# Expert layers on two 64-row halves of TensorE, their results added to two sets of rows

### What does this kernel compute?

```python
h2 = _layernorm(x, ln2_g, ln2_b)
t = h2.reshape(-1, d)                         # 1088 x 192
logits = t @ gate_w.T + gate_b                # 8 experts
top_val, top_idx = jax.lax.top_k(logits, 2)
score = jax.nn.softmax(top_val, axis=-1)
cw = jnp.zeros((T, E), t.dtype).at[jnp.arange(T)[:, None], top_idx].add(score)
out = jnp.zeros_like(t)
for e in range(8):
    he = jax.nn.gelu(t @ w1[e].T + b1[e], approximate=False)   # 192 -> 768
    ye = he @ w2[e].T + b2[e]                                  # 768 -> 192
    out = out + cw[:, e:e + 1] * ye
return x + out.reshape(b, n, d)
...
h = _layernorm(h + ...)                       # last step, then the output
```

### What was edited?

The array is used as two halves of 64 rows throughout the tile loop. The gathered rows are stored with 256 columns (features 0 to 191 and then 0 to 63 again, before: 128 to 191 again), and are transposed in three pieces by two halves of the tile, so that partitions 0 to 63 hold one third of the features and partitions 64 to 127 the next. Each half of the array then forms every other block of hidden values from three contractions of 64, and the second layer contracts each hidden block as two halves into two banks, which VectorE adds up while scaling. The second layer's weights are copied per tile into a fixed buffer (`w2_now`) by VectorE. The tile loop of TensorE is written out instead of using a loop instruction. There are two sets of result rows in memory: even tiles add to one, which starts as x plus the biases, odd tiles to the other, which starts as zeros; each add waits for the one before it in its own set. Both are loaded at the end and VectorE sums them.

```diff
--- before.py
+++ after.py
@@ -43,7 +43,9 @@
 EXPERTS, HIDDEN, TOPK = 8, 768, 2
 HT = HIDDEN // P
 REST = DIM - P
-W1_COLS = HIDDEN + HIDDEN // 2 + HT
+W1_HALF = HIDDEN // 2
+W1_COLS = 3 * W1_HALF + HT
+THIRDS = DIM // REST
 TT = -(-TOKENS // P)
 TPAD = TT * P
 TC = 3 * P
@@ -1159,7 +1161,7 @@
 
         act.wait_ge(normed, c + 1)
         full = min((c + 1) * 3, SHARE_T)
-        for to, cols in ((slice(0, DIM), slice(0, DIM)), (slice(DIM, 2 * P), slice(P, DIM))):
+        for to, cols in ((slice(0, DIM), slice(0, DIM)), (slice(DIM, DIM + REST), slice(0, REST))):
             act.dma_start(W["rows_n"][c * TC:full * P, to].rearrange("(t p) e -> p t e", p=P),
                           W["normed"][:, c * 3:full, cols]).then_inc(W["rows_stored"], 16)
             if c == NC - 1:
...
@@ -1260,8 +1262,8 @@
     S = lambda n: sem(f"moe_{n}")
     w1, normed = W["w1_buf"], W["normed"]
     w2 = W["w2_buf"]
-    rowin = sb("rowin", [P, 4, 2 * P])
-    rowT = sb("rowT", [P, 2, 2, P])
+    rowin = sb("rowin", [P, 4, DIM + REST])
+    rowT = sb("rowT", [P, 2, THIRDS, P])
     w1_now = sb("w1_now", [P, 2, W1_COLS])
     hT = W["z"].rearrange("p t e -> p (t e)")[:, 0:2 * HIDDEN].rearrange("p (r n) -> p r n", r=2)
     y = sb("y", [P, 4, DIM])
@@ -1308,12 +1310,17 @@
     row_in, x_tr, rowT_done, w1_set, h_mm, g_done, y_mm, y_done = (
         [S(f"row_in{i}") for i in range(4)], S("x_tr"), S("rowT"), S("w1_set"), S("h_mm"), S("g_done"),
         S("y_mm"), S("y"))
-    marked, found, rows_known, base_stored, added = S("marked"), S("found"), S("rows_known"), S("base_stored"), S("added")
+    marked, found, rows_known, base_stored = S("marked"), S("found"), S("rows_known"), S("base_stored")
+    added = [S(f"added{half}") for half in range(2)]
+    other = W["tT_all"].rearrange("p a n -> p (a n)")[:, 0:TT * DIM].rearrange("p (t e) -> p t e", e=DIM)
     back_in = [S(f"back_in{c}") for c in range(NC)]
     cw_set, cw_tr, cwT_done, b2_mm, biased = S("cw_set"), S("cw_tr"), S("cwT"), S("b2_mm"), S("biased")
     stat, powed, final, out_done = S("stat"), S("pow"), S("final"), S("out")
     STORED = 16 * (2 * NC + 2)
     AHEAD = 5
+    ROW_HALVES, ROW_BANKS, HIDDEN_BANK, Y_BANKS = (slice(0, REST), slice(REST, P)), (0, 1), 2, (6, 7)
+    y_first, w2_set = S("y_first"), S("w2_set")
+    w2_now = W["q_all"]
     BIAS_BANK = (6, 7, 0, 5, 4)
     U = 4
 
@@ -1346,18 +1353,24 @@
             return slice(c * TC, full * P), slice(c * 3, full)
 
         sp.wait_ge(W["fills_set"], 1)
-        sp.dma_start(acc[TOKENS:TOKENS + P, :], W["zeros"]).then_inc(base_stored, 16)
+        sp.dma_start(sums[0][TOKENS:TOKENS + P, :], W["zeros"]).then_inc(base_stored, 16)
+        rest = (TOKENS + P) % P
+        sp.dma_start(sums[1][0:TOKENS + P - rest, :].rearrange("(t p) e -> p t e", p=P),
+                     W["zeros"][:, None, :].to_broadcast([P, TT, DIM])).then_inc(base_stored, 16)
+        sp.dma_start(sums[1][TOKENS + P - rest:TOKENS + P, :], W["zeros"][0:rest, :]).then_inc(base_stored, 16)
         for c in range(NC):
             sp.wait_ge(biased, 3 * (c + 1))
             rows, tiles_of = by_chunks(c)
-            sp.dma_start(acc[rows, :].rearrange("(t p) e -> p t e", p=P), x_all[:, tiles_of, :]).then_inc(base_stored, 16)
-        sp.dma_start(acc[SHARE_T * P:TOKENS, :], x_all[0:TAIL, SHARE_T, :]).then_inc(base_stored, 16)
-
-        sp.wait_ge(added, 16 * MT)
-        for c in range(NC):
-            rows, tiles_of = by_chunks(c)
-            sp.dma_start(x_all[:, tiles_of, :], acc[rows, :].rearrange("(t p) e -> p t e", p=P)).then_inc(back_in[c], 16)
-        sp.dma_start(x_all[0:TAIL, SHARE_T, :], acc[SHARE_T * P:TOKENS, :]).then_inc(back_in[NC - 1], 16)
+            sp.dma_start(sums[0][rows, :].rearrange("(t p) e -> p t e", p=P), x_all[:, tiles_of, :]).then_inc(base_stored, 16)
+        sp.dma_start(sums[0][SHARE_T * P:TOKENS, :], x_all[0:TAIL, SHARE_T, :]).then_inc(base_stored, 16)
+
+        for half, to in enumerate((x_all, other)):
+            sp.wait_ge(added[half], 16 * MT // 2)
+            for c in range(NC):
+                rows, tiles_of = by_chunks(c)
+                sp.dma_start(to[:, tiles_of, :], sums[half][rows, :].rearrange("(t p) e -> p t e", p=P)
+                             ).then_inc(back_in[c], 16)
+            sp.dma_start(to[0:TAIL, SHARE_T, :], sums[half][SHARE_T * P:TOKENS, :]).then_inc(back_in[NC - 1], 16)
         flat = out.rearrange("b s e -> (b s) e")
         for c in range(NC):
             sp.wait_ge(final, c + 1)
@@ -1381,11 +1394,10 @@
             pool.wait_ge(y_done, i + 1)
             if i == 0:
                 pool.wait_ge(rows_known, 2)
-                pool.wait_ge(base_stored, 16 * (NC + 2))
-            else:
-                pool.wait_ge(added, 16 * i)
-            pool.indirect_dma_start(out=acc, out_offset=bass.IndirectOffsetOnAxis(ap=target[:, i, None], axis=0),
-                                    in_=y[:, i % 4, :], in_offset=None, compute_op=ALU.add).then_inc(added, 16)
+                pool.wait_ge(base_stored, 16 * (NC + 4))
+            at_least(pool, added[i % 2], 16 * (i // 2))
+            pool.indirect_dma_start(out=sums[i % 2], out_offset=bass.IndirectOffsetOnAxis(ap=target[:, i, None], axis=0),
+                                    in_=y[:, i % 4, :], in_offset=None, compute_op=ALU.add).then_inc(added[i % 2], 16)
 
         for i in range(MT + AHEAD):
             if i < MT:
@@ -1425,43 +1437,48 @@
         last.then_inc(found, 1)
         busy_work(pe, W, psum[:, 3, :], 2)
         pe.wait_ge(biased, TT)
-        pe.wait_ge(w2_in, 16 * EXPERTS // 2)
         pe.wait_ge(slot_done, 2)
 
         def row_transposes(i, j):
             pe.wait_ge(row_in[j], i // 4 * 16 + 16)
-            at_least(pe, rowT_done, 2 * i)
-            pe.transpose(psum[:, 0, 0:P], rowin[:, j, 0:P], W["identity"])
-            last = pe.transpose(psum[:, 0, P:2 * P], rowin[:, j, P:2 * P], W["identity"])
+            at_least(pe, rowT_done, THIRDS * i)
+            for third in range(THIRDS):
+                for rows, bank in zip(ROW_HALVES, ROW_BANKS):
+                    last = pe.transpose(psum[:, bank, third * REST:(third + 1) * REST],
+                                        rowin[rows, j, third * REST:third * REST + P], W["identity"][rows, rows])
             last.then_inc(x_tr, 1)
 
         def hidden(i, j):
-            pe.wait_ge(rowT_done, 2 * (i + 1))
+            pe.wait_ge(rowT_done, THIRDS * (i + 1))
             pe.wait_ge(w1_set, i + 1)
             at_least(pe, g_done, 2 * (i - 1))
-            def block_of(m):
-                return psum[:, 1 + j % 2 * 2 + m % 2, m // 2 * P:(m // 2 + 1) * P]
-
+            for n in range(HT // 2):
+                for third in range(THIRDS):
+                    at = third * W1_HALF + n * P
+                    for half, rows in enumerate(ROW_HALVES):
+                        last = pe.matmul(psum[:, HIDDEN_BANK + j % 2 * 2 + half, n * P:(n + 1) * P],
+                                         w1_now[rows, j % 2, at:at + P], rowT[rows, j % 2, third, :],
+                                         start=(n == 0 and third == 0),
+                                         stop=(n == HT // 2 - 1 and third == THIRDS - 1))
+            last.then_inc(h_mm, 1)
+
+        def results(i, j):
+            pe.wait_ge(g_done, 2 * (i + 1))
+            pe.wait_ge(w2_set, i + 1)
+            at_least(pe, y_done, i)
             for m in range(HT):
-                pe.matmul(block_of(m), w1_now[:, j % 2, m * P:(m + 1) * P], rowT[:, j % 2, 0, :], start=(m < 2), stop=False)
-            for m in range(HT):
-                part = slice(m % 2 * REST, (m % 2 + 1) * REST)
-                last = pe.matmul(block_of(m), w1_now[part, j % 2, HIDDEN + m // 2 * P:HIDDEN + (m // 2 + 1) * P],
-                                 rowT[part, j % 2, 1, :], start=False, stop=(m >= HT - 2))
-                if m >= HT - 2:
-                    last.then_inc(h_mm, 1)
-
-        def results(i, j):
-            e = expert_of(i, mybir.EngineType.PE)
-            pe.wait_ge(g_done, 2 * (i + 1))
-            at_least(pe, y_done, i - 1)
-            for m in range(HT):
-                last = pe.matmul(psum[:, 6 + j % 2, 0:DIM], hT[:, j % 2, m * P:(m + 1) * P],
-                                 w2[:, bass.ds(e, 1), m, :].rearrange("p a n -> p (a n)"),
-                                 start=(m == 0), stop=(m == HT - 1))
+                for rows, bank in zip(ROW_HALVES, Y_BANKS):
+                    last = pe.matmul(psum[:, bank, 0:DIM], hT[rows, j % 2, m * P:(m + 1) * P],
+                                     w2_now[rows, j % 2, m * DIM:(m + 1) * DIM], start=(m == 0), stop=(m == HT - 1))
             last.then_inc(y_mm, 1)
 
-        by_tiles(pe, [(0, row_transposes), (1, hidden), (2, results)])
+        for n in range(MT + 2):
+            if n < MT:
+                row_transposes(n, n % 4)
+            if 1 <= n <= MT:
+                hidden(n - 1, (n - 1) % 4)
+            if n >= 2:
```

(60 more changed lines are left out.)

### What did one profiled run look like?

The page is one execution under the profiler, slowest core; times in us unless marked ns, Lnnn a source line. Parts: engine busy times, 40 slices in busy tenths (PEclk is TensorE's granted clock), DMA queues, the critical chain, the costliest instruction groups (busy, mean ns, idle before and its releaser), DMA issues. The chain is left out here.

```text
span 838.8 us, 16677 instructions
## 1 busy us (share of the span) xinstructions
PE 728.9 (87%) x5753; PEld 633.0 (75%) x5754; DVE 504.8 (60%) x1007; ACT 435.2 (52%) x840; POOL 421.2 (50%) x375
## 2 busy tenths in 40 slices
PE   4999999999999803778889888999899989999990
PEld 4888888888888603778879878776467677999990
DVE  3888888888888711455555556597758773222222
ACT  1787887877877811434444444333263322555540
POOL 3666666666666433477777777000300212565642
PEclk9999999999999955789999999999899966999995
DMA  9855549955798369465555555300000583223323
GB/s 223 239 141 145 151 122 248 242 159 151 193 244 260 130 131 238 148 170 150 151 145 148 148 150 156 94 2 2 1 1 4 230 260 101 45 45 55 45 29 89
DMA packets 76107, 112.92 MB, mean 135 GB/s; under 512 B 8696, under 2 KB 55709, under 8 KB 75677
## 3 DMA queue, kind: packets, MB, share of 16 engines
q1 hardware_dynamic: 58846, 75.03, 32.5%
q0 software_dynamic: 14336, 35.40, 16.6%
q10 hardware_dynamic: 2880, 1.90, 0.7%
HBM read 90.99 MB, written 21.32 MB: 134 GB/s over the span
## 5 line engine op out<-in xcount | busy, mean ns | idle before, releaser
L590 PE MATMUL psum<-power,tT 128*128 128x192 f32 x864 | 163.5, 349 | 63.9 <-DVE tT L717 63.7
L590 PEld LDWEIGHTS psum<-power,tT 128*128 128x128 f32 x864 | 151.7, 204 | 72.8 <-issue 42.6
L531 POOL DMA_INDIRECT rows<-power_table,rank_row x144 | 145.3, 1009 | 67.3 <-issue 54.2
L325 PE MATMUL ps<-dft,fold 112*112 112x97 f32 x1536 | 167.2, 263 | 11.4 <-POOL fold L292 11.4
L325 PEld LDWEIGHTS ps<-dft,fold 112*112 112x112 f32 x1536 | 166.4, 180 | 11.6 <-issue 11.0
L717 DVE SCALAR_TENSOR_TENSOR tT<-rows,swaps,scaled 128x384 f32<-128x384 f32 x144 | 82.7, 617 | 119.6 <-ACT scaled L645 119.5
L645 ACT ACTIVATE scaled<-rows,swaps 128x384 f32<-128x384 f32 x144 | 80.5, 607 | 137.8 <-DMA rows<-power_table,rank_row 137.8
L299 POOL TENSOR_TENSOR ss<-uv 97x388 f32<-97x388 f32 x96 | 82.2, 878 | 96.8 <-ACT uv L365 96.8
L397 DVE TENSOR_TENSOR folded<-ps,far 112x388 f32<-112x388 f32 x192 | 98.5, 554 | 45.2 <-ACT far L353 45.2
L292 POOL TENSOR_TENSOR fold<-img 112x896 f32<-112x896 f32 x48 | 103.3, 2153 | 14.8 <-DMA img<-in_x 9.8
L414 DVE TENSOR_TENSOR uv<-ps,odd 97x388 f32<-97x388 f32 x192 | 97.9, 551 | 2.6 <-ACT odd L358 2.6
(11 more groups left out here) (176 smaller groups left out, 921.9 us busy)
## 6 DMA issues: line engine op xcount, KB each, us to landing
img<-in_x SPq DMA_DIRECT2D x48, 784.0 KB, 5.2
power_table<-power SPq DMA_DIRECT2D x16, 576.0 KB
power<-in_w_tok SPq DMA_DIRECT2D x3, 1728.0 KB, 10.3
power<-in_w SPq DMA_DIRECT2D x8, 579.0 KB, 7.8
power<-in_w SPq DMA_DIRECT2D x4, 1152.0 KB, 10.7
rows<-power_table,rank_row POOLq DMA_INDIRECT x144, 3.1
power_table<-power SPq DMA_DIRECT2D x1, 1200.0 KB
power_table<-power SPq DMA_DIRECT2D x1, 1072.0 KB, 14.3
```

What stands on the lines that cost most here:

```text
L325: last = pe.matmul(ps1[0:HALF, j % 2, i, col:col + FREQ], fold[:, j // UPG % FOLD_RING, part, x0:x0 + HALF], dft[:, part * FREQ:(part + 1) ...
L531: pool.indirect_dma_start(out=rows[:, j % RING, half, :], out_offset=None, in_=table[0:RECORDS if j % CHUNKS < PLAIN else RECORDS + P * (L ...
L590: last = pe.matmul(ps[:, q % 2, 0:DIM], points[:, j % SWAPPED, c, s].rearrange("p h b -> p (h b)"), wt[:, c, s, chunk, :], start=(chunk == ...
```

### What were the times without the change?

| what | value |
| --- | --- |
| time, median of 3 runs | 841.28 us (838.41 to 847.24) |
| the profiled execution, from the first to the last instruction (no other time of it is recorded) | 838.8 us |
| PE (TensorE matmul) busy | 728.9 us, 87% |
| DVE (VectorE) busy | 504.8 us, 60% |
| ACT (ScalarE) busy | 435.2 us, 52% |
| POOL (GpSimd) busy | 421.2 us, 50% |
| share of the chain that ended last: DMA, of it `result_rows<-moe_y,moe_target` | 10%, 9% |

### Did it help?

Run time went down by 0.72%.

The changed kernel takes 833.66 us (median of 10 runs, 829.57 to 837.53) against 839.93 us beside it: ratio 0.9928, 95% interval 0.9904 to 0.9952, so about 6 us faster.

A forecast was written before the change was run, and what follows sets the result against it. The prediction took TensorE (4.57 us per tile) as the limit, with the serial adds (4.30 us) just behind. Its terms, -6.5 - 3.5 + 1.2, gave about -9 us on 841.28: 832 us, range 824 to 845.

The forecast's parts named there:

- the passage between 128-row and 64-row products: In TensorE's tile loop: switching between full and half height can shrink, some 0.2 us of the 0.87 us half-height group.
- 2.0 us for the first layer: TensorE, per tile: 36 half-height records at 0.055 us each for the first layer of the experts, 2.0 us.
- 2.0 for the second: TensorE, per tile: 24 half-height records at 0.0825 us each for the second layer, 2.0 us.
- 0.3 for the transposes: TensorE, per tile: six transposes take 0.3 us of the expected 4.3 us.
- the strongest way to the other side: TensorE: half-height records keep 0.0725 us, 5.2 us per tile, kernel near 853 us; slower by over 1% given 0.14.
- the serial adds: Adds to result rows, one every 4.30 us: would become the limit once TensorE's tile went below that.
- the last two adds: End of the tile loop: with two sets of rows they overlap instead of queueing, about 3.5 us gained.
- VectorE's second copy: After the last product: VectorE's second copy of the result costs about 0.5 us.
- the final sum: After the reload at the end: summing the two sets of rows costs about 0.7 us more.
- TensorE's share: Tile loop: TensorE needs 4.3 us per tile against 4.57, 6.5 us gained over 24 tiles.

### Why was the prediction right in its time and wrong in its parts?

The prediction was 832 us; measured are 833.66, against 839.93 beside it.

**The main cause.** The kernel before had two limits in the tile loop within 0.06 us of each other: TensorE, 4.57 us per tile, and the adds to memory, each waiting for the landing of the one before it, 4.51 us per tile once TensorE no longer held them. Only the two parts of the change together move the end. With the half-height products and one set of rows the kernel took 838.37 us (ratio 0.9986, interval 0.9958 to 1.0015): TensorE ended 4.8 us sooner, and the last add began no sooner (118.9 us after the source rows were known, against 118.6). With two sets of rows and the products as before it took 841.43 us (ratio 0.9995, 0.9965 to 1.0025): the adds were free, and TensorE needed 4.57 us as before. Both together: 833.66 us, ratio 0.9928 (0.9904 to 0.9952), and one add every 4.15 us.

**What TensorE gained.** The prediction said that what shrinks is the passage between 128-row and 64-row products, not the products. That held. It put the passage there and back at 0.2 us, and reckoned a tile from its records, 2.0 us for the first layer, 2.0 for the second and 0.3 for the transposes, 4.3 in all. Measured are 0.39 us for the passage and 2.06 + 1.96 + 0.18 = 4.20 for the tile: the records were priced right, the transposes too high. The trace of the kernel before shows why 0.2 was half of the passage. The last record at full height and the first pair of half-height records (start us, us, line):

```profile
720.63 0.28 PE L1446 MATMUL psum<-moe_rowT,moe_w_now 128*128 128x128 f32 x1
720.84 0.38 PE L1449 MATMUL psum<-moe_rowT,moe_w_now 64*128 64x128 f32 x2
```

By the starts in the trace, records at full height begin 0.112 us apart, and half-height records start in pairs, also 0.112 apart. At the passage to half height the first pair starts after 0.205 and the second 0.214 after it, instead of 0.112 each; at the passage back the first record at full height starts 0.207 after the last pair, where 0.112 would do, and the next after 0.267 instead of 0.163. The four excesses add up to 0.39 us; the prediction had looked only at the time of the half-height group. The products themselves cost the same at either height: two half-height records take 2 x 2.06/36 = 0.114 us for 128 columns and 2 x 1.96/24 = 0.163 for 192, one full-height record 0.112 and 0.163. Bringing one passage back in the changed kernel, with the second layer at full height, gave 4.54 us per tile and took the gain away (839.32 us, ratio 0.9995, 0.9967 to 1.0023); two more passages per tile in the kernel before, by the order of the same products alone, gave 5.36 us per tile and 860.39 us (one run). The Trainium skill, "TensorEngine Tiling (Array Packing)", section Key Properties, states that a change of the tiling mode drains the engine. These traces agree in that such a change costs time, 0.39 us for a passage there and back; what the engine does in that time they do not show.

**What the strongest way to the other side was.** It had half-height records keep their mean of 0.0725 us in the kernel before, which gave 5.2 us per tile and some 853 us. They did not: without passages they take 2.06/36 = 0.057 us. The mean had the passage in it. (Its 2.2 us for the second layer does not follow from that mean either; by columns, 24 records would take 2.6.)

**The worth of the second set.** The prediction said that the serial adds would become the limit as soon as TensorE went below their 4.30 us, and then priced the second set at 3.5 us for the last two adds alone. The first half was right and the price was the wrong kind of term: by itself the set is worth nothing that these runs can tell from noise, and beside the half-height products it makes all of the gain (838.37 us without it, 833.66 with it). A rhythm taken from the last two adds (4.30 us) is also not the one that serial adds hold: with landings of 3.46 to 4.63 us they came 4.51 us apart.

**Where the rest went.** At 0.37 us per tile, 24 tiles give 8.9 us; the stretch from the source rows to the end of normalising got 4.1 shorter. TensorE's end came 5.8 us sooner: its first hidden layer ran at half the granted clock (3.69 us instead of 2.06, 1.6 lost), and its last results waited 1.05 us for VectorE, since each tile now takes both result banks. The last add started 2.2 us sooner after that, net of VectorE's second copy (0.45 us). The end behind it got 3.8 us longer, where the prediction had about 0.7 for the final sum: the last add landed in 5.35 us instead of 3.44, with the reload of the first set beside it, and 11.8 us instead of 9.9 passed from its landing to the end of normalising, with three sums of 0.77, 0.65 and 0.68 us on VectorE in the chain. With the reload held back until both sets were complete the last add landed in 3.52 us, and the same time stood behind it: 17.2 us from the last add's start to the end of normalising either way. In hundredths, 5.75 + 2.17 - 3.80 = 4.12 us.

**What was luck.** The prediction's sum for this stretch was -6.5 for TensorE, -3.5 for the last two adds and +1.2 for the second copy and the final sum, -8.8 us in all; the stretch gave -4.1. TensorE's share was near (-5.8), because a tile gained more than reckoned and the start and the last tile took some of it back. The end was the term mis-sized most, +0.7 against +3.8. That the time came out within 2 us of the forecast is owed to some 2 us of the gain that lie outside the stretch and that the prediction did not have, and to the kernel before, which took 839.93 us beside the changed one and not the 841.28 from which the sum was taken.

**What stays open.** The stretch that was changed accounts for 4.1 us in the two profiled executions; the medians differ by 6.3, with an interval of some 4 to 8 us. About 0.5 us of the difference lies before the first or after the last instruction: the time is longer than the profiled span by 2.3 us in the kernel before and by 1.8 in the changed one (medians of 29 and 10 executions). The rest may lie ahead of the tile loop, where TensorE and VectorE work through the same instructions in both kernels. From the start of the last matmul of the stage that makes the tokens (L590, in the changed kernel L592) to the source rows, the three profiled executions with the products as before took 168.4 to 169.8 us, the four with half-height products 163.3 to 165.6; TensorE's granted clock between 590 and 620 us was 0.89 in each of the three and 0.94 to 1.00 in the four. Seven executions do not tell whether that comes with the change. The two kernels with half-height products whose stretch did not get shorter (132.4 and 132.3 us, against 131.9) took 0.9986 and 0.9995 of the time of the kernel before; by these, what lies outside the stretch is worth some 1 to 2 us, with intervals of about 2.4 us either way.

### What carries over to other kernels?

When two limits of a loop lie within a few per cent of each other, price each part of a change against the other limit, held by itself: here neither part alone gave a gain clear of noise. Count the passages between 128-row and 64-row products in TensorE's order, as they cost more than the products' height does; put products of one height together, or cut all of them to that height. Splitting a serial chain of accumulating transfers into two sets frees the loop and lengthens the end (by 3.8 us here), so price the second reload and the sum before counting the gain.

### What did the runs show of the hardware that was not expected?

- The granted clock at the start of the tile loop differed between executions of the same instructions. In the changed kernel it was 1.00 in the window of the first transposes, 0.55 (mostly the lower of the two levels, 1.2 GHz) in the 3.8 us after it, and 1.00 again from 707.2 us; in the run with the reload held back, at the same place of the program, it was 1.00 throughout. Windows (us, busy us of PE, PEld, DVE, ACT, POOL, clock), the changed kernel:

```profile
701.30:703.40 2.10, 0.74 (x14) 0.65 (x16) 0.00 (x0) 1.16 (x3) 1.70 (x2) 1.00 0.46 125
703.40:707.20 3.80, 3.80 (x47) 3.80 (x44) 0.00 (x0) 1.16 (x4) 1.90 (x2) 0.55 0.36 108
707.20:711.30 4.10, 4.10 (x70) 4.10 (x68) 1.43 (x2) 4.10 (x15) 0.00 (x0) 1.00 0.00 0
```

and the same place with the reload held back:

```profile
701.80:703.90 2.10, 0.72 (x14) 0.64 (x16) 0.00 (x0) 1.15 (x3) 1.70 (x2) 1.00 0.48 125
703.90:707.70 3.80, 3.80 (x75) 3.80 (x74) 0.00 (x0) 2.77 (x10) 1.89 (x2) 1.00 0.38 108
```

  In both, TensorE had been busy for only 0.74 and 0.72 of the 2.10 us before. The dip costs 3.69 - 2.06 = 1.6 us; it also stood in the run with half-height products and one set of rows (3.69 us for the first hidden layer there too), and not in the one with the second layer at full height (2.06).
- An accumulating transfer of 128 rows, with a reload of some 0.8 MB starting 0.2 us after it, landed in 5.35 us; with the reload starting 1.55 us after it (two sets, products as before) in 3.84, and with none beside it in 3.52. Each is one transfer of one execution.
